# Moving opening work between VectorE, GpSimd and ScalarE, and reordering graphs, in a fused graph-convolution and 30-step feed-forward kernel

## What was changed

Only the opening and step 0 are touched; steps 1 to 29 keep their order and their instructions.

- TensorE: 8 products of zeros at the start in place of 15, and the one between duos 0 and 1 is gone. Graphs 0 and 1 are weighed ahead of duo 1's gathers, not behind them. Step 0 transposes duos 0 and 1 before it sums graphs 6 and 7.
- The relation weights are loaded on ScalarE's DMA queue, third of four loads, in place of SyncE's.
- ScalarE copies the gathered sums of graphs 0 and 1 before it normalizes duo 1, computes the first H of graphs 0 to 3, and has another order in step 0.
- VectorE drops `low(3)`, the first H of graphs 0 to 3, and the first two root operations of duos 2 and 3, gets one more small operation (the shift for ScalarE's H), and mixes the last masks with the root of duos 2 and 3. Its `add_gnn(3)` and what follows from it come behind the first H of duo 2 with `g_stats(0, 0)` between.
- GpSimd takes `low(3)` and those two root operations of duos 2 and 3, and may start the biased inputs when the masks are done.

```diff
@@ -92,7 +92,7 @@
-WARM_AT_START = 15
+WARM_AT_START = 8
 WARM_PER_MASK = 1
@@ -257,6 +257,7 @@
         shift_ready = sems("shift_ready", DUOS)
+        first_shift = sem("first_shift")
         duo_root = sems("duo_root", DUOS)
@@ -304,7 +305,6 @@
             load(sp, x_in, x, (2, 4), x_loaded[2])
-            sp.dma_start(gw_sb[:], gw).then_inc(gw_loaded, 16)
             sp.dma_start(rows[:], vectors.rearrange("(a k) c -> a k c", a=1).to_broadcast([P, 4, P])).then_inc(
@@ -342,13 +342,32 @@
                 pool.wait_ge(loaded, 16)
-            pool.wait_ge(hi_ready[3], 1)
+            pool.wait_ge(mask_ready[2], R)
             for j in range(PER_WAVE):
                 with_bias(j)
+            pool.wait_ge(hi_ready[3], 1)
+            pool.wait_ge(xn_ready[3], 1)
+            nc.gpsimd.tensor_tensor(part[:, 1, 3], xn[:, 3], part[:, 0, 3], ALU.subtract).then_inc(lo_ready[3], 1)
             nc.gpsimd.tensor_tensor(fw_w[:], fw_sb[:], lnw_row, ALU.mult).then_inc(fw_scaled, 1)
+            with_bias(2)
             nc.gpsimd.tensor_tensor(fw_b[:], fw_sb[:], lnb_row, ALU.mult).then_inc(fw_scaled, 1)
-            for j in range(PER_WAVE, DUOS):
-                with_bias(j)
+            with_bias(3)
+            def first_root_start(j):
+                w, at = divmod(j, PER_WAVE)
+                of_duo = blocks(factors[:, w, at * DUO * BLOCK:(at + 1) * DUO * BLOCK])
+                pool.wait_ge(root_op[w], root_ops(w, 0))
+                pool.wait_ge(stats_ready[j], 2)
+                v = st[:, j].rearrange("p (g k) -> p g k", k=3)[:, :, 2]
+                nc.gpsimd.tensor_scalar(of_duo[:, :, V_AT:V_AT + 3 * DEGREE:3],
+                                        v.unsqueeze(2).to_broadcast([P, DUO, DEGREE]), P * EPS, 1.0, ALU.add,
+                                        ALU.mult).then_inc(duo_root[j], 1)
+                pool.wait_ge(duo_root[j], 1)
+                y = of_duo[:, :, Y_AT - 1:Y_AT - 1 + 3 * (DEGREE + 1)].rearrange("p g (a b) -> p g a b", b=3)
+                bits = of_duo[:, :, V_AT].unsqueeze(2).unsqueeze(3).to_broadcast([P, DUO, DEGREE + 1, 2])
+                nc.gpsimd.tensor_scalar(y[:, :, :, 1:3].bitcast(I32), bits.bitcast(I32), -0.5, MAGIC, ALU.mult,
+                                        ALU.add).then_inc(duo_root[j], 1)
@@ -366,6 +385,8 @@
                 w_cent_ready, 1)
+            first_root_start(2)
+            first_root_start(3)
             pool.wait_ge(bt_copied, 1)
@@ -401,6 +422,7 @@
             load(act, adj_in, adj_t, (1, 2), adj_loaded[1])
+            act.dma_start(gw_sb[:], gw).then_inc(gw_loaded, 16)
             load(act, adj_in, adj_t, (2, 4), adj_loaded[2])
@@ -428,9 +450,9 @@
             cast_adj(1)
-            normed(1)
             for g in range(DUO):
                 copy_h(g)
+            normed(1)
             act.wait_ge(adj_loaded[2], 16)
@@ -440,6 +462,13 @@
+            def first_h(g):
+                j, e = divmod(g, DUO)
+                act.wait_ge(first_shift, 1)
+                nc.scalar.activation(H[:, j, e], x1[:, j, e], ACT.Identity, bias=mean_r[:, 0, g:g + 1],
+                                     scale=root_of(g)).then_inc(h_ready[g], 1)
@@ -494,19 +523,32 @@
+            first_h(1)
+            first_h(0)
             tanh_of_graph(0, 1)
+            tanh_of_graph(0, 0)
+            first_h(2)
+            tanh_of_graph(0, 2)
+            first_h(3)
+            tanh_of_graph(0, 3)
+            turned_weights()
+            silu_of_graph(0, 1)
+            silu_of_graph(0, 0)
+            tanh(0, 2)
+            silu(0, 1)
+            tanh_of_graph(0, 6)
+            tanh_of_graph(0, 7)
             for i in range(STEPS):
-                tanh_of_graph(i, 0)
-                tanh_of_graph(i, 2)
-                if i == 0:
-                    turned_weights()
-                silu_of_graph(i, 1)
-                tanh_of_graph(i, 3)
-                tanh(i, 2)
-                tanh_of_graph(i, 6)
-                silu_of_graph(i, 0)
-                tanh_of_graph(i, 7)
-                silu(i, 1)
+                if i > 0:
+                    tanh_of_graph(i, 0)
+                    tanh_of_graph(i, 2)
+                    silu_of_graph(i, 1)
+                    tanh_of_graph(i, 3)
+                    tanh(i, 2)
+                    tanh_of_graph(i, 6)
+                    silu_of_graph(i, 0)
+                    tanh_of_graph(i, 7)
+                    silu(i, 1)
                 silu(i, 2)
@@ -636,11 +678,16 @@
             x_stats(3)
-            root_steps(0, 1, 0, 2)
+            root_step(0, 1, 0)
+            masks(2, (0,))
+            root_step(0, 1, 1)
+            masks(2, (1,))
+            root_step(0, 1, 2)
+            masks(2, (2,))
             shift(2)
             shift(3)
+            masks(2, (3,))
             high(2)
-            masks(2, range(R))
             high(3)
@@ -656,44 +703,38 @@
                 j, e = divmod(g, DUO)
-                if j < PER_WAVE:
-                    wait_root(1, 0)
-                else:
-                    wait_duo_root(j)
+                wait_duo_root(j)
                 ts(H[:, j, e], x1[:, j, e], mean_of(g), root_of(g), ALU.subtract, ALU.mult).then_inc(h_ready[g], 1)
+            def first_scan(j):
+                w, at = divmod(j, PER_WAVE)
+                columns = slice(at * DUO * BLOCK, (at + 1) * DUO * BLOCK)
+                dve.wait_ge(duo_root[j], 2)
+                nc.vector.tensor_tensor_scan(root[:, w, columns], factors[:, w, columns], coefs[:, factor_of(1), columns],
+                                             0.0, ALU.mult, ALU.add).then_inc(duo_root[j], 1)
             add_gnn(0)
-            low(3)
             x1_stats(0)
...
             x1_stats(1)
-            dve.wait_ge(fw_scaled, 2)
             root_step(1, 0, 0)
+            dve.wait_ge(fw_scaled, 1)
             nc.vector.reduce_sum(w_mean[:], fw_w[:], AX.X).then_inc(w_mean_step, 1)
             root_step(1, 0, 1)
-            nc.vector.reduce_sum(b_sum[:], fw_b[:], AX.X)
-            root_step(1, 0, 2)
             dve.wait_ge(w_mean_step, 1)
             ts(w_mean[:], w_mean[:], 1.0 / P, None, ALU.mult).then_inc(w_mean_step, 1)
+            root_step(1, 0, 2)
+            wait_root(1, 0)
+            stt(out=mean_r[:, 0], in0=moment(0, 1), scalar=-1.0, in1=blocks(root[:, 0])[:, :, ROOT_AT], op0=ALU.mult,
+                op1=ALU.mult).then_inc(first_shift, 1)
             add_gnn(2)
-            first_h(1)
-            first_h(0)
             x1_stats(2)
-            first_h(2)
-            duo_root_step(1, 2, 0)
-            first_h(3)
-            duo_root_step(1, 2, 1)
-            add_gnn(3)
-            duo_root_step(1, 2, 2)
-            x1_stats(3)
+            dve.wait_ge(fw_scaled, 2)
+            nc.vector.reduce_sum(b_sum[:], fw_b[:], AX.X).then_inc(w_mean_step, 1)
+            first_scan(2)
             first_h(4)
-            duo_root_step(1, 3, 0)
             first_h(5)
-            duo_root_step(1, 3, 1)
-            duo_root_step(1, 3, 2)
-            first_h(6)
-            first_h(7)
@@ -733,10 +774,18 @@
+            add_gnn(3)
+            x1_stats(3)
+            g_stats(0, 0)
+            first_scan(3)
+            first_h(6)
+            first_h(7)
             for i in range(STEPS):
...
                     add_tanh(i, j)
-                for j in range(3):
+                if i > 0:
+                    g_stats(i, 0)
+                for j in range(1, 3):
                     g_stats(i, j)
@@ -787,15 +836,16 @@
-            for j in range(PER_WAVE):
-                if j == 1:
-                    pe.wait_ge(hi_ready[1], 1)
-                    warm_up(WARM_PER_MASK, into=h_ps[3][:, 0:P])
+            def gathers(j):
                 for c in range(PARTS):
...
                         gather(j * DUO + e, c)
-            for g in (0, 1, 2):
+            gathers(0)
+            for g in range(DUO):
                 weigh(g)
+            gathers(1)
+            weigh(2)
             gather(4, 0)
@@ -808,6 +858,7 @@
             pe.wait_ge(w_cent_ready, 1)
+            pe.wait_ge(w_mean_step, 3)
             pe.wait_ge(ident_ready, 1)
@@ -846,23 +897,20 @@
                 first_h_plus_tanh(g)
-            pe.wait_ge(w_eff_ready, 1)
-            pe.wait_ge(bt_copied, 1)
+            for e in (1, 0):
+                turn_of_graph(0, e)
+            turn(0, 1)
+            for g in (6, 7):
+                first_h_plus_tanh(g)
             for i in range(STEPS):
...
                         plus_tanh(i, g)
-                turn_of_graph(i, 1)
-                if i > 0:
+                    turn_of_graph(i, 1)
                     plus_tanh(i, 6)
-                else:
-                    first_h_plus_tanh(6)
-                turn_of_graph(i, 0)
-                if i > 0:
+                    turn_of_graph(i, 0)
                     plus_tanh(i, 7)
-                else:
-                    first_h_plus_tanh(7)
-                turn(i, 1)
+                    turn(i, 1)
```

## The program it belongs to

```python
x = x + gnn(layernorm(x), adj)          # x: 64 graphs of 128 nodes x 128 channels; eps 1e-5
x = x + ffn(layernorm(x))

def gnn(x, adj):                        # adj: integers, relation 1..4 counts (here 0 or 1)
    masks = (adj[None] == rel_ids[:, None, None, None])
    h = einsum('rbnm,bmd->rbnd', masks, x)
    return einsum('rbnd,rdo->bno', h, weight) + bias

def ffn(h):                             # 30 times
    h = h + 0.01 * tanh(h)
    h = h * sigmoid(h)
    h = layernorm(h) * ln_w + ln_b
    h = h @ W.T + b
    return h
```

## Baseline

| | before |
|---|---|
| time, median of 2 runs | 155.42 us (155.19 to 155.66) |
| time of the profiled execution | 154.79 us |
| its span, slowest core | 153.0 us |
| granted TensorE clock, mean of each core | 0.998 to 1.000 |
| TensorE products busy | 147.3 us (96%) |
| VectorE busy | 143.6 us (94%) |
| ScalarE busy | 136.1 us (89%) |
| GpSimd busy | 62.7 us (41%) |
| relation weights (gw_sb), issue to landing | 6.3 us |

### One profiled run, no edit

The page is one execution under the profiler, slowest core; times in us unless marked ns, Lnnn a source line. Parts: engine busy times, 40 slices in busy tenths (PEclk is TensorE's granted clock), DMA queues, the critical chain, the costliest instruction groups (busy, mean ns, idle before and its releaser), DMA issues.

```text
span 153.0 us, 4249 instructions; the slowest of 8 cores (152.5 to 153.0 us)
## 1 busy us (share of the span) xinstructions
PE 147.3 (96%) x1212; PEld 138.9 (91%) x1212; DVE 143.6 (94%) x520; ACT 136.1 (89%) x533; POOL 62.7 (41%) x253
## 2 busy tenths in 40 slices
PE   7969999999999999999999999999999999999991
PEld 7857989999999999999999999999999999999991
DVE  0798999999999999999999999999999999999993
ACT  3485579999999999999999999999999999999990
POOL 4004626655633434444333344444343343444341
PEclk9999999999999999999999999999999999999999
DMA  5820000000000000000000000000000000000003
GB/s 112 240 76 4 2 0 0 4 4 0 0 2 4 2 0 4 0 2 0 0 6 2 0 2 4 0 0 6 0 2 0 0 4 0 2 9 0 0 0 137
DMA packets 1607, 2.43 MB, mean 16 GB/s; under 512 B 176, under 2 KB 816, under 8 KB 1584
## 3 DMA queue, kind: packets, MB, share of 16 engines
q1 hardware_dynamic: 1152, 1.64, 3.8%
q10 hardware_dynamic: 432, 0.52, 1.4%
HBM read 1.64 MB, written 0.52 MB: 14 GB/s over the span
## 4 chain that ended last, share of the span: by engine, by line
PE 80%; DVE 11%; DMA 2%; ACT 2%; issue 2%; POOL 0%; DVEq 0%; POOLq 0%
PE ps L844 35%; PE ps L827 25%; PE ps L833 15%; PE ps L838 4%; DVE st L528 3%; DMA x_in<-in_x 2%; DVE H L663 1%; DVE part L606 1%; DVE mask L619 1%; DVE o_sb L727 1%; DVE x L651 1%; DVE part L613 1%; ACT xn L419 1%; POOL xg L339 0%; DVE root L568 0%
## 5 line engine op out<-in xcount | busy, mean ns | idle before, releaser
L844 PE MATMUL ps<-w_eff,g_t 128*128 128x128 f32 x480 | 70.7, 280 | 0.0
L844 PEld LDWEIGHTS ps<-w_eff,g_t 128*128 128x128 f32 x480 | 60.5, 191 | 1.8
L827 PE MATMUL ps<-T,ident 128*128 128x128 f32 x348 | 56.2, 279 | 0.0
L727 DVE SCALAR_TENSOR_TENSOR ps<-ps,root,b_row 128x128 f32<-128x128 f32 x174 | 54.7, 344 | 0.1
L528 DVE BATCH_NORM_STATS2 st<-G 128x6 f32<-128x256 f32 x120 | 48.8, 427 | 1.1
L827 PEld LDWEIGHTS ps<-T,ident 128*128 128x128 f32 x348 | 47.8, 191 | 0.6
L470 ACT ACTIVATE T<-ps 128x128 f32<-128x128 f32 x174 | 44.6, 275 | 0.0
L382 POOL TENSOR_SCALAR factors<-st 128x8 f32<-128x8 f32 (+1 forms) x90 | 19.9, 221 | 54.4 <-DVE st L528 52.0
L488 ACT COPY g_t<-ps 128x256 f32<-128x256 f32 x120 | 41.5, 381 | 0.0
L833 PE MATMUL ps<-ident,G 128*128 128x128 f32 x180 | 33.6, 290 | 0.0
L479 ACT ACTIVATE G<-ps 128x256 f32<-128x256 f32 x60 | 23.4, 390 | 0.0
(11 more groups left out here) (61 smaller groups left out, 96.2 us busy)
## 6 DMA issues: line engine op xcount, KB each, us to landing
out<-o_sb SPq DMA_DIRECT2D x2, 256.0 KB, 2.2
adj_in<-in_adj ACTq DMA_DIRECT2D x2, 128.0 KB, 4.2
x_in<-in_x SPq DMA_DIRECT2D x2, 128.0 KB, 4.0
x_in<-in_x SPq DMA_DIRECT2D x1, 256.0 KB, 6.1
adj_in<-in_adj ACTq DMA_DIRECT2D x1, 256.0 KB, 6.6
gw_sb<-in_L_gnn_weight SPq DMA_DIRECT2D x1, 256.0 KB, 6.3
rows<-in_vectors SPq DMA_DIRECT2D x1, 256.0 KB, 6.3
fw_sb<-in_L_ffn_W SPq DMA_DIRECT2D x1, 64.0 KB, 6.5
```

The costliest lines, as they stand in the source:

```text
L727: done = stt(out=into, in0=result_ps[g], scalar=root_of(g), in1=x1b[:, j, e] if final else b_row[:], op0=ALU.mult, op1=ALU.add)
L827: nc.tensor.matmul(u_ps[g], ident[:], T[:, j, e], start=False, stop=True, skip_group_check=True).then_inc(sum_ready[g], 1)
L844: nc.tensor.matmul(result_ps[g], g_t[:, j, e], w_eff[:], start=False, stop=True, skip_group_check=True).then_inc(product_ready[g], 1)
```

## Measured

The edit cost 1.8% of the run time.

The kernel after took 158.19 us (median of 11 runs, 157.45 to 159.58), the kernel before 155.10 us at that time (10 runs). The ratio is 1.018, with a 95% interval of 1.014 to 1.022: slower by 3.1 us. In a few executions a whole die ran at a lower clock (173 us and more); the ratios leave them out, the medians with their ranges don't.

What follows compares the result with a forecast made beforehand. Two chains bound the stretch before about 24 us: TensorE to the last weigh (19.33 us), then the tail to 23.67 us. Sum: 155.4 less 0.3, and 0.1 for removed waits on GpSimd, gives 155.0 us, range 154.2 to 155.9.

Steps and rivals of the forecast that it cites:

- Only the stretch before about 24 us of the span can change: Opening and step 0: only the time before about 24 us can change, so what counts is how much earlier the loop starts.
- I expect the last weigh 0.2 to 0.4 us earlier: TensorE's opening: the last weigh, ending at 19.33 us before, was to come 0.2 to 0.4 us earlier.
- the 1.9 us of weighing moved forward: TensorE's opening: weighing graphs 0 and 1 early moves 16 of 24 products, 1.9 us of TensorE.
- the gap that should hold it: TensorE's opening: a stretch in which it was busy for only 1.12 of 2.00 us, toward which the weighing moves.
- the delay of VectorE by ScalarE's copies: Opening: copies ahead of duo 1's normalization delay its low part and so VectorE, busy for 1.99 of 2.00 us; no separate size.
- The tail: From the last weigh at 19.33 us to step 0's last silu at 23.67 us: 4.3 us, staying about as long.
- The term put at nothing: Root operations on GpSimd, before step 0: they add handoffs, given no size of their own; the tail stays about as long.
- its work on duo 3 could not start before the last weigh anyway: VectorE before step 0: it loses some 1.8 us and low(3), but duo 3's work could not start before the last weigh.
- The first H on ScalarE: Before step 0's last silu: four first H go to ScalarE, 1.2 us more in front of the tanh and silu.
- the rival in which ScalarE becomes the limit of step 0: Step 0: ScalarE limits and g_stats(0, 0) holds VectorE for its silu; four H at 0.30 us uncovered, 156.3 us.
- The strongest rival: ScalarE limiting step 0, 156.3 us, or a clock fall after fewer zero products, the same or worse; slower by over 2%: 0.02.
- the one stretch that I looked at: Opening: 2.00 us in which TensorE was busy for 1.12 us, VectorE for 1.99 us, and a clock of 1.00 was granted.

Runs made afterwards that it cites:

- the other half alone: Kernel before with first H of graphs 0 to 3 on ScalarE, low(3) and root operations on GpSimd, new step 0, old opening: 156.17 us, ratio 1.006.

## Looking back

### Why the prediction was wrong

The prediction was 155.0 us, slightly faster, with a range of 154.2 to 155.9 us; the kernel took 158.19 us, 3.1 us more than the 155.1 us of before.

**The main cause is the opening's first half: TensorE is left idle around 7.3 to 10.1 us, its clock falls to half on some core in every execution, and the slowest of eight cores sets the time.** With that half of the change alone (fewer zero products, relation weights on ScalarE's queue, graphs 0 and 1 weighed first) the kernel took 158.1 us, the whole loss; with the other half alone it took 156.2 us and no core fell. With the whole change and eight products of zeros put into the gap no core of 72 fell and the time was 156.7 us. So the half clock is 1.5 of the 3.1 us. The core of the profiled execution idled 2.80 us for the relation weights, the granted clock went from 1.00 to 0.50, and its next 16 products took 3.76 us where another core's took 2.02 us. The Trainium skill, page "TensorE: Matmul & The Clock Gate", section "Part 1: The HAM clock gate", says that the array runs at 1.2 GHz in its idle state and that activity releases it to 2.4 GHz; by that rule, the trace agrees, 0.50 against 1.00.

Step by step:

- "Only the stretch before about 24 us of the span can change." Wrong by 0.3 to 0.5 us. The loop's instructions are the same, but single steps of it got 0.14 and 0.28 us longer, at the same steps on every core. In the 19th ScalarE stood 0.20 us at a silu, for nothing that the profile shows. Which steps are hit moved with each edit of ScalarE's instructions ahead of the loop (7th and 19th with the first half alone, 1st and 11th with the second), and stayed when only TensorE's and GpSimd's were edited; VectorE's were edited along with ScalarE's each time. That it is the fetching of ScalarE's instructions was argued from this and not tested. The Trainium skill, page "Runtime: NRT & Kernel Launch", section "Instruction fetch mechanics", says that an engine refills its instructions in blocks and that crossing one is "mostly hidden"; no run here shows that the 0.20 us are such a crossing.
- "I expect the last weigh 0.2 to 0.4 us earlier", the last weigh being TensorE's final 32 recorded products with the relation weights. The opposite: on cores at full clock it came 0.4 to 0.7 us later on five, and 0.95 and 1.8 us later on the two where the relation weights landed at 9.0 and 9.7 us. I had counted the 1.9 us of weighing moved forward and the gap that should hold it, but neither when its operand lands nor what the weighing had been covering in its old place. The relation weights came at 7.6 to 9.9 us; the old order wanted them at 9.6 us or later, the new one at 7.9 us. The weighing of graph 2 now follows duo 1's gathers at once and stands 0.47 us for ScalarE's copy of their sums. The high parts, slower beside GpSimd's additions, cost TensorE another 0.21 to 0.51 us on five cores. And the delay of VectorE by ScalarE's copies, which I had named, measured 0.55 to 0.71 us at the low part of duo 1 (9.22 for 8.67 us, 9.37 for 8.66 us). These are read from traces; no run takes one of them back alone.
- The tail "behind the last weigh" of 4.3 us, up to step 0's last silu, "stays about as long". It took 4.66 us. The term put at nothing is the handoff of duo 2's root to GpSimd: VectorE waits 0.50 us for it, then computes the first H of duo 2, and so begins duo 3's input and bias 0.68 us behind the last weigh, against 0.17 us before. I had written that its work on duo 3 could not start before the last weigh anyway; it now starts later than that. The first H on ScalarE was mis-sized as well (0.44 to 0.48 us, not VectorE's 0.30 us, so four are 1.84 and not 1.2 us), but it is not what the tail waited for, as ScalarE then stood 0.39 us for VectorE's H of duo 3. So the rival in which ScalarE becomes the limit of step 0 (156.3 us) did not come about either.
- The strongest rival was named rightly as to kind in its last sentence ("a fall of the clock after fewer zero products"), and weighed wrongly. Slower by over 2% got a chance of 2%, because the one stretch that I looked at had a clock of 1.00. In that stretch TensorE was busy for 1.12 of 2.00 us, behind more products of zeros; the change took away eight of those, put a wait for a load in their place, and I should have listed the new idle stretch (gathers done at 7.3 us, weights at up to 10 us) and priced it at half clock. At 22 fallen cores of 96, 88% of executions on eight cores would have at least one if cores fell independently (an estimate); all 12 executions had one.

What the other runs took away from my own later theories: putting duo 1's gathers back into the gap brought 156.8 us, but 5 of 32 cores still fell (and 11 of 72 with GpSimd's wait put back too), in the traces behind an idle 1.75 us, so the wait for the weights alone is not the cause of falls; it makes each one dearer (156.4 against 154.9 us of span). Fifteen zero products with the new order made falls rare (1 of 24) but held up the gathers, and the time was still about 157.0 us. And GpSimd's additions beside VectorE's high parts stretched these from 1.11 to 2.01 us for four; with duo 1's gathers back in the gap and GpSimd's wait for the high parts put back too, the time was the same (156.83 and 156.79 us), since in that order TensorE is still weighing when they end, on four of six full-clock cores. What the overlap costs in the kernel after, where five of seven cores do wait for them, stays open. The Trainium skill, page "SBUF — State Buffer", section "Who interferes with whom", says that VectorE's tensor_scalar can contend with GpSimd for a shared port pair; the trace agrees with a slowdown, 2.01 against 1.11 us.

Where the 3.1 us lie, then, by the spans of the cores: the slowest core took 153.3 us before and 156.4 us after (medians). The slowest core at full clock took 154.75 us after, so the half clock is 1.6 us of it, which the kernel with the gap filled confirms (slowest core 154.9 us). Another 1.1 us every core lost at full clock (medians 153.95 against 152.9 us). The last 0.4 us is a wider spread of the full-clock cores, and in the profiled execution it goes with the landing of the relation weights: the core that got them at 9.7 us took 154.9 us, the one that got them at 7.6 us took 154.0 us. Of the 1.1 us, core 2 shows 0.68 us up to the last weigh, 0.33 us from there to the first scaled result of step 0, and 0.28 us in the loop, less 0.3 us behind the last scaled result.

### What to carry to other kernels

Work that is moved forward to fill an engine's gap needs its operand forward too: set the landing time of the load, on the slowest core, against the new time of need. Products that compute nothing are part of the schedule; whoever removes them, or puts a wait behind them, should list TensorE's new idle stretches and price what follows at half clock. Work that is handed to an idle engine needs a price for the handoff, where the giver waits for it ahead of work on the critical chain. On eight cores the slowest counts, so an event that one core in four or five has is in nearly every execution.

### What was not expected of the hardware

- The clock fell on some cores and not on others with nearly the same idle: it fell behind 2.07, 2.39 and 2.80 us of waiting for the weights, and held on cores that waited 2.02 us (first half alone) and 2.42 us (kernel after, a core of 154.9 us of span). With duo 1's gathers back in the gap it fell on two cores behind 1.75 us and held on five others behind the same 1.75 us.
- An ordinary loop of 30 equal steps, 4.28 us each, has single steps of 4.42 to 4.56 us whose place moved with edits of what precedes the loop.
- ScalarE's scale and shift of 128x128 float32 from SBUF to SBUF took 0.44 to 0.48 us, VectorE's 0.30 us.
